# Dense contexts of both heads copied out of PSUM and inverted on VectorE, with the bias rows and output projections of the first block moved

## The chip, the cores and the metric

The kernel runs on the 8 cores of one Trainium2 chip. Each core works on one batch element of 2048 tokens, and the cores do not talk to each other. The metric is the device time in microseconds (us) of the slowest core. Times in the traces are of one profiled execution, on its slowest core (core 6).

## What is computed

A post-norm block: causal attention over all 2048 tokens with a relative factor on the scores, a layer norm, then two layers of windowed attention with a gated feed-forward, and a last layer norm. Cut to what matters here:

```python
# layer 0, dense attention: 16 heads of 64
scores = einsum(q, k) * rel_emb[clip(abs(i - j), 0, 16)]
attn = softmax(where(causal, scores, -inf) / 8)
x = layernorm(x + (attn @ v) @ Wo + bo)          # Wo: "OP" tasks, bo: "AB" tasks
for l in (0, 1):                                  # windowed attention, 8 heads, window 512
    h = shift_token(x); q, k, v = split(h @ wqkv[l])
    x = x + local_attention(rotary(l2norm(q)), rotary(l2norm(k)), v) @ wo[l]
    h = layernorm(shift_token(x)); a, g = split(h @ w1[l] + b1[l])
    x = x + (a * gelu(g)) @ w2[l] + b2[l]
return layernorm(x)
```

## The kernel before

**Dense stage.** The 16 heads are taken in 8 pairs. A pair has four rows, one for each block of 512 queries, and a row has 3, 7, 11 or 15 units (36 in a pair). A unit is one tile of 128 keys for both heads: TensorE makes the scores of both (`tensor_scores`, L632) into one of two PSUM tensors, VectorE multiplies the part near the diagonal (`vector_near`, L955), ScalarE takes the exponential of 128x1024 (`scalar_prob`, L1193), GpSimd masks diagonal tiles (L1412, L1416), and TensorE adds the context (`tensor_context`, L651) to the two banks of PSUM 2. The values are stored with 64 columns of ones beside them, so that the half of the bank that a head does not use holds its sum of exponentials. At a row's end ("CD" tasks) the context is divided by the sums: ScalarE takes Ln of the sums of either head (L1202) and Exp with scale -1 (L1206), and VectorE multiplies (L966) from PSUM into CTX. The next row's first context waits for that. Between the units stand the projections of the next pair (L590, L586), whose two banks VectorE empties (L902 and L903 for queries, L906 for keys, L909 for values), norms of the bias (L602, L918) and weight casts by DMA from GpSimd (L1437).

**First local block.** After the last pair comes block 0 of the local layers: eight query and key tiles (QK, L767; L775 and L779 turn and norm them; VectorE L1065, L1076, L1081, L1090; GpSimd L1487, L1492), 16 score tiles (S, L795, with Exp L1310 and mask L1503), contexts (AV, L813; the division is `vector_context`, L1099 to L1110), and the output (WO, L828). Then come the shifted layer norm (ST, AP: L1124 to L1136), its turn (TN, L741, with L1329 on ScalarE) and the feed-forward (F, L857), which is nearly all TensorE. Into block 0 are woven the 32 output projections of the dense stage (OP, L718), two to a chunk of 128 tokens; VectorE adds them to the input rows (L1040, L1042) once a DMA from GpSimd has added the bias row `bo` to these (AB, L1429); then the layer norm follows (L1050 to L1058, L1262) and a store (L1O, L1600). The input rows of chunks 0 to 11 lie in the X tensors (loads LDA), those of 12 to 15 in three buffers S3 (loads LDS, L1592), of which the first is used twice.

**What sets the order.** `timeline()` gives each task a place in one list, and each engine runs its own tasks strictly in that order, each with its waits. A number in `put` is a place in the list, not a time. `LDF` are the 256 KB loads of feed-forward weights on SyncE's queue (L1637), ten buffers deep; the first waits until the last OP has read the memory they share. `LDB` loads the bias `b2`, which GpSimd adds (L1514) ahead of the column task of the next block (L1479).

## Time and profile before

| | us |
|---|---|
| median of 3 runs (lowest to highest) | 2140.57 (2133.98 to 2341.44) |
| the profiled execution | 2138.64 |
| its span on core 6, the slowest | 2136.9 |
| spans of the eight cores | 2109.9 to 2136.9 |
| mean granted TensorE clock | 0.962 of 2.4 GHz |
| busy over the span: PE, ACT, DVE, POOL | 88%, 48%, 42%, 27% |

The span runs from the first to the last instruction of a core, and the execution's own time is 1.7 us more. PE is TensorE, PEld its weight loads, DVE VectorE, ACT ScalarE, POOL GpSimd, SP SyncE. The shares are means over stages with different limits.

### The profile page before, as it was taken

How to read it: one execution, taken by the hardware profiler on the slowest of the kernel's cores; microseconds unless marked ns; L12 is line 12 of the kernel's file. 1: busy time of each engine (PE TensorE's matmuls, PEld its weight loads, DVE VectorE, ACT ScalarE, POOL GpSimd, SP SyncE). 2: the span in 40 equal slices, each digit the busy share in tenths (PEclk: the TensorE clock that was granted, in tenths of full speed). 3: DMA queues.
4: the chain of work that ended last, by engine and by line, in shares of the span. 5: the costliest groups of instructions: out<-in, count | busy, mean ns of one | idle time of the engine just before them, and what ended most of it. 6: DMA issues, size and time to landing. Idle time of an engine off the chain costs nothing.

```text
span 2136.9 us, 30399 instructions; the slowest of 8 cores (2109.9 to 2136.9 us)
## 1 busy us (share of the span) xinstructions
PE 1872.4 (88%) x9153; PEld 807.2 (38%) x9336; DVE 905.4 (42%) x1488; ACT 1030.9 (48%) x1265; POOL 578.8 (27%) x615
## 2 busy tenths in 40 slices
PE   6888886787866599999989999999998999999896
PEld 2333332222322333443443344345344434434442
DVE  2444442444377053425435343552535534354422
ACT  0578786887732247137424713713643471373310
POOL 3333333331240233214223321312412322131100
PEclk9999998998988699999999999999999999999998
DMA  8233657334283755886886775457347445634753
GB/s 128 50 60 60 99 85 143 50 60 104 82 214 109 172 148 145 203 195 158 194 195 194 164 208 177 153 183 205 119 143 229 133 134 171 194 103 116 202 153 99
DMA packets 118382, 306.14 MB, mean 143 GB/s; under 512 B 15698, under 2 KB 20562, under 8 KB 115508
## 3 DMA queue, kind: packets, MB, share of 16 engines
q1 hardware_dynamic: 105156, 232.22, 34.9%
q0 software_dynamic: 13072, 71.97, 21.6%
q8 instruction: 84, 1.38, 0.3%
q14 instruction: 70, 0.57, 0.1%
HBM read 325.75 MB, written 67.63 MB: 184 GB/s over the span
## 4 chain that ended last, share of the span: by engine, by line
PE 67%; ACT 10%; DVE 8%; DMA 7%; issue 7%; SPq 0%; POOL 0%; ACTq 0%; DVEq 0%; POOLq 0%
PE PS L857 23%; PE PS L878 10%; PE PS L767 5%; PE PS L651 5%; DMA M<-wfB 4%; PE PS L632 3%; PE PS L590 3%; PE PS L813 3%; PE PS L755 3%; PE PS L828 2%; ACT M L1193 2%; PE PS L741 2%; PE PS L586 2%; PE PS L795 2%; ACT M L1202 2%
## 5 line engine op out<-in xcount | busy, mean ns | idle before, releaser
L857 PE MATMUL PS<-M 128*128 128x512 bf16 (+1 forms) x2676 | 657.3, 385 | 33.9 <-DMA M<-wfB 25.2
L857 PEld LDWEIGHTS PS<-M 128*128 128x128 bf16 (+1 forms) x2752 | 260.7, 99 | 340.0 <-issue 75.4
L1193 ACT ACTIVATE M<-PS,DS 128x1024 bf16<-128x1024 f32 (+1 forms) x288 | 297.5, 1062 | 105.4 <-DVE PS L955 75.3
L878 PE MATMUL PS<-M 128*128 128x512 bf16 x1374 | 335.8, 381 | 2.2 <-issue 0.3
L1145 DVE SCALAR_TENSOR_TENSOR M<-PS,COL,M 128x512 bf16<-128x512 f32 (+1 forms) x176 | 131.0, 748 | 390.8 <-PE PS L857 317.5
L1503 POOL TENSOR_TENSOR M<-M,MSK 128x256 bf16<-128x256 bf16 (+1 forms) x152 | 140.1, 922 | 329.2 <-ACT M L1310 328.8
L1310 ACT ACTIVATE M<-PS,LMX 128x1024 bf16<-128x1024 f32 (+3 forms) x152 | 158.8, 1045 | 118.8 <-PE PS L795 118.3
L878 PEld LDWEIGHTS PS<-M 128*128 128x128 bf16 (+1 forms) x1408 | 136.3, 98 | 167.3 <-issue 31.2
L651 PE MATMUL PS<-M 128*128 128x512 bf16 (+3 forms) x622 | 163.3, 364 | 16.0 <-POOL M L1412 12.3
L1487 POOL TENSOR_TENSOR M<-M 128x512 bf16<-128x512 bf16 x64 | 71.4, 1120 | 388.5 <-DVE M L1065 331.3
L590 PE MATMUL PS<-M 128*128 128x512 bf16 x493 | 142.3, 395 | 25.4 <-DMA M<-xB 17.9
L632 PE MATMUL PS<-M 64*128 64x512 bf16 (+7 forms) x880 | 113.9, 311 | 57.4 <-ACT M L1193 56.3
L1514 POOL TENSOR_TENSOR M<-M 128x1024 f32<-128x1024 f32 x32 | 74.2, 2349 | 278.7 <-DVE M L1136 278.7
L1341 ACT ACTIVATE M<-PS,COL 128x512 f32<-128x512 f32 (+1 forms) x176 | 114.0, 685 | 71.5 <-PE PS L857 70.5
L767 PE MATMUL PS<-M 128*128 128x512 bf16 x505 | 122.9, 383 | 6.1 <-DVE M L1076 4.7
L1316 ACT ACTIVATE RSL<-MVL,DS 128x4 f32<-128x4 f32 x8 | 2.4, 298 | 249.3 <-DVE MVL L1127 249.3
L741 PE MATMUL PS<-EYE,M 128*128 128x128 f32 x512 | 82.7, 288 | 40.4 <-DVE M L1136 28.4
L955 DVE TENSOR_TENSOR PS<-PS,GNT 128x288 f32<-128x288 f32 (+1 forms) x96 | 53.0, 553 | 112.2 <-PE PS L632 111.7
L632 PEld LDWEIGHTS PS<-M 64*128 64x128 bf16 x880 | 34.0, 94 | 175.9 <-issue 175.8
L1161 DVE TENSOR_TENSOR M<-M,PS 128x512 f32<-128x512 f32 x64 | 42.1, 688 | 133.3 <-PE PS L878 133.3
L1412 POOL TENSOR_TENSOR M<-M,MSK 128x256 bf16<-128x256 bf16 x64 | 43.8, 684 | 188.1 <-ACT M L1193 187.7
L795 PE MATMUL PS<-M 64*128 64x512 bf16 (+1 forms) x448 | 57.9, 307 | 41.9 <-ACT M L1310 41.6
(109 smaller groups left out, 2222.0 us busy)
## 6 DMA issues: line engine op xcount, KB each, us to landing
M<-wfB SPq DMA_DIRECT2D x520, 256.0 KB, 3.3
wfB<-wfH POOLq DMA_DIRECT2D x64, 512.0 KB, 7.2
M<-wlB SPq DMA_DIRECT2D x64, 512.0 KB, 4.3
wlB<-wlH POOLq DMA_DIRECT2D x16, 512.0 KB, 6.2
M<-boH POOLq DMA_DIRECT2D x16, 512.0 KB, 11.3
...
```

The lines of the kernel that those rows point to most:

```text
L590: mm = e.matmul(k.gbank(g), w, v.XB[:, c, 512 * t.i:512 * t.i + 512], start=c == 0, stop=c == 7)
L632: mm = e.matmul(s[:, 512 * h + lo:512 * h + hi], v.K[p % 2][rows, 128 * piece.c:128 * piece.c + 128], q[rows, at:at + hi - lo], start=True ...
L651: mm = e.matmul(k.bank(2, h)[:, piece.q:piece.q + piece.hi - piece.lo], v.V[p // 4][:, piece.c, p % 4, 64 * h:64 * h + 128], v.A[:, n % 7, ...
L741: mm = e.transpose(k.gbank(g)[:, 128 * i:128 * i + 128], src, k.EYE[:, :])
L767: mm = e.matmul(k.gbank(g), w[:, c, side, :], v.HT[:, c, tok:tok + 512], start=c == 0, stop=c == 7)
L857: mm = e.matmul(out, w[:, c, 0:rows], v.HN[n % 2][:, c, :], start=c == 0, stop=c == 7)
L878: mm = e.matmul(k.bank(i // 2, i % 2), v.MC[0:rows, kk, 128 * i:128 * i + 128], w[0:rows, kk % 2, :], start=kk == 0, stop=kk == 21)
L1145: e.scalar_tensor_tensor(v.MC[0:rows, kk, :], k.bank(in_bank(u) // 2, in_bank(u) % 2)[0:rows, :], k.COL[0:rows, n // 4, kk:kk + 1], v.G[kk ...
L1193: e.activation(v.A[:, n % 7, :, lo:512], s[:, :, lo:512], AF.Exp, bias=v.bias[p % 2][:, u.qt:u.qt + 1]).then_inc(*k.s.prob.tick(n))
L1310: e.activation(a[:, :, lo:hi], k.ps[2][:, :].rearrange("p (h t) -> p h t", h=2)[:, :, lo:hi], AF.Exp, bias=k.LMX[:, 4 + l:5 + l], scale=8. ...
L1341: e.activation(v.G[kk % 2][lo:hi, :], k.bank(in_bank(u) // 2, in_bank(u) % 2)[lo:hi, :], AF.Gelu, bias=k.COL[lo:hi, n // 4, 22 + kk:23 + k ...
L1503: e.tensor_tensor(a, a, mask, op=ALU.mult).then_inc(*k.s.smask.tick(q))
```

## The change

At a row's end VectorE now does all the work, in four steps. Step 0 copies both banks whole to SBUF (OUT), and the copies alone free the banks. Step 1 turns the sums in 32x32 blocks, step 2 clamps, inverts and turns back, step 3 multiplies from the copies. It is the method of `vector_context`, but from SBUF. ScalarE has no part in it. The list puts the next row's first context 2.4 places behind instead of 3.0. In the list, the bias rows AB of chunks 0 to 5 come later and spread out, those of chunks 6 to 15 behind the QK tasks; S3 has a fourth buffer, in the memory of `b2`, so that `LDB` waits for the last store from it. The output projections of chunks 6 to 15 stand one place apart and all ahead of the shifted norm. The first ten `LDF` stand right behind the last WO task. The first turn (TN) waits for one store, not three.

```diff
-ROW_GAP = 3.0
+ROW_GAP = 2.4
...
-            for i in range(2):
-                put(context + 0.1 + i, "CD", n, i)
+            for i in range(4):
+                put(context + (0.1, 1.4, 2.3, 3.1)[i], "CD", n, i)
...
+    start = FIRST_LOCAL
     for ch in range(12):
-        put(D0 + 4 * NU + 6 + ch if ch < 6 else ended + 0.3 + 0.1 * ch, "AB", 0, ch)
-    start = FIRST_LOCAL
-    for j in range(3):
+        put(D0 + 4 * NU + 30 + 8 * ch if ch < 6 else start + 28.3 + 0.6 * (ch - 6), "AB", 0, ch)
+    for j in range(4):
         put(start + 25, "LDS", 0, 12 + j)
-        put(start + 25.5, "AB", 0, 12 + j)
-    put(start + 46.6, "LDS", 0, 15)
-    put(start + 46.7, "AB", 0, 15)
+        put(start + 34.3 + 0.6 * j, "AB", 0, 12 + j)
     for ch in range(16):
...
-            elif ch < 15:
-                at = start + 22.05 + 1.5 * (g - 12)
             else:
-                at = start + 54 + 2 * (g - 30)
+                at = start + 33 + g - 12
             put(at, "OP", 0, ch, dh)
...
-    put(start + 47, "LDB", 0)
+    put(start + 57.2, "LDB", 0)
...
-            put(base + s - 9, "LDF", n, s)
+            put(base + s - 9 if n or s >= 10 else FIRST_LOCAL + 53.4 + 0.1 * s, "LDF", n, s)
...
+    v.OUT = [k.at(207888, 512, F32), k.OUT[:, :]]
...
-    v.S3 = [k.at(57344 + 4096 * j, 1024, F32) for j in range(3)]
+    v.S3 = [k.at(off, 1024, F32) for off in (57344, 61440, 65536, 182288)]
...
-        e.wait_ge(*k.s.norm.at(p if u.qt else p - 1, u.qt - 1 if u.qt else 3, 1))
+        e.wait_ge(*k.s.outd.at(n - 1, 1))
...
 def vector_dense_context(k, e, v, n, step):
+    p, qt = n // NU, UNITS[n % NU].qt
     if step == 0:
-        return
-    p, qt = n // NU, UNITS[n % NU].qt
-    for h in range(2):
-        own, sums = slice(64 * h, 64 * h + 64), slice(64 - 64 * h, 128 - 64 * h)
-        e.wait_ge(*k.s.inv.at(n, h))
-        e.tensor_tensor(v.CTX[own, p, 512 * qt:512 * qt + 512], k.bank(2, h)[own, :], v.INV[sums, :],
-                        op=ALU.mult).then_inc(*k.s.norm.tick(p, qt, h))
+        e.wait_ge(*k.s.ctxd.at(n))
+        if n >= NU:
+            e.wait_ge(*k.s.norm.at(p if qt else p - 1, qt - 1 if qt else 3, 1))
+        for h in range(2):
+            e.tensor_copy(v.OUT[h], k.bank(2, h)).then_inc(*k.s.outd.tick(n, h))
+    elif step == 1:
+        for h in range(2):
+            sums = slice(64 - 64 * h, 128 - 64 * h)
+            e.wait_ge(*k.s.outd.at(n, h))
+            e.transpose(v.TS[sums, :], v.OUT[h][sums, :]).then_inc(*k.s.ts.tick("d", p, qt, h))
+    elif step == 2:
+        cols = v.TS.rearrange("p (c j) -> p c j", j=32)[:, :, 0:1]
+        e.wait_ge(*k.s.ts.at("d", p, qt, 1))
+        e.tensor_scalar(cols, cols, 1e-30, None, op0=ALU.max).then_inc(*k.s.rc.tick("d", p, qt, 0))
+        e.wait_ge(*k.s.rc.at("d", p, qt, 0))
+        e.reciprocal(k.RC[:, :], cols.rearrange("p c j -> p (c j)")).then_inc(*k.s.rc.tick("d", p, qt, 1))
+        e.wait_ge(*k.s.rc.at("d", p, qt, 1))
+        e.transpose(v.INV, k.RC[:, :].unsqueeze(2).to_broadcast([128, 16, 32])).then_inc(*k.s.iv.tick("d", p, qt))
+    else:
+        e.wait_ge(*k.s.iv.at("d", p, qt))
+        for h in range(2):
+            own, sums = slice(64 * h, 64 * h + 64), slice(64 - 64 * h, 128 - 64 * h)
+            e.tensor_tensor(v.CTX[own, p, 512 * qt:512 * qt + 512], v.OUT[h][own, :], v.INV[sums, :],
+                            op=ALU.mult).then_inc(*k.s.norm.tick(p, qt, h))
...
-def scalar_inverse(k, e, v, n):
-    p, qt = n // NU, UNITS[n % NU].qt
-    e.wait_ge(*k.s.ctxd.at(n))
-    for h in range(2):
-        sums = slice(64 - 64 * h, 128 - 64 * h)
-        e.activation(v.TS[sums, :], k.bank(2, h)[sums, :], AF.Ln, bias=v.tiny[sums]).then_inc(*k.s.inv_ln.tick(n, h))
-    for h in range(2):
-        sums = slice(64 - 64 * h, 128 - 64 * h)
-        e.wait_ge(*k.s.inv_ln.at(n, h))
-        e.activation(v.INV[sums, :], v.TS[sums, :], AF.Exp, scale=-1.0).then_inc(*k.s.inv.tick(n, h))
...
-        elif t.kind == "CD":
-            if t.i == 0:
-                scalar_inverse(k, e, d, t.n)
...
     if t.n == 0 and t.i == 0:
-        e.wait_ge(*k.s.st_s0.at(15))
+        e.wait_ge(*k.s.st_s0.at(12))
+    elif t.n == 1 and t.i == 0:
...
-    if ch == 15:
-        e.wait_ge(*k.s.st_s0.at(12))
-    e.dma_start(out=v.S3[(ch - 12) % 3], in_=k.xN[128 * ch:128 * ch + 128, :]
-                ).then_inc(*(k.s.ld_s0, k.s.ld_s1, k.s.ld_s2)[(ch - 12) % 3].tick(ch))
+    e.dma_start(out=v.S3[ch - 12], in_=k.xN[128 * ch:128 * ch + 128, :]
+                ).then_inc(*(k.s.ld_s0, k.s.ld_s1, k.s.ld_s2, k.s.ld_s3)[ch - 12].tick(ch))
...
 def sync_bias(k, e, v, n):
     if n == 0:
-        e.wait_ge(*k.s.prob.at(NG - 1))
+        e.wait_ge(*k.s.st_s3.at(15))
     else:
```

VectorE at the end of the last row of the third pair and into the fourth, before: L966 is the multiply of a row's end, L955 the near factors, L902 and L903 empty a query bank.

```order
L955 TENSOR_TENSOR PS<-PS,GNT 128x2x144
L902 TENSOR_SCALAR M<-PS 128x512
L903 TENSOR_SCALAR M<-PS,DS 128x512
L966 TENSOR_TENSOR M<-PS,M 64x512 x2
L902 TENSOR_SCALAR M<-PS 128x512
L903 TENSOR_SCALAR M<-PS,DS 128x512
L955 TENSOR_TENSOR PS<-PS,GNT 128x2x144
```

The same place in the change, from one row's copies (L964) to its multiplies (L982); L953, L900 and L901 are the old L955, L902 and L903.

```order
L964 COPY M<-PS 128x512
L964 COPY OUT<-PS 128x512
L953 TENSOR_TENSOR PS<-PS,GNT 128x2x144
L900 TENSOR_SCALAR M<-PS 128x512
L901 TENSOR_SCALAR M<-PS,DS 128x512
L969 STREAM_TRANSPOSE M<-M 64x512
L969 STREAM_TRANSPOSE M<-OUT 64x512
...
L973 TENSOR_SCALAR M<-M 128x16
L975 RECIPROCAL RC<-M 128x16
L977 STREAM_TRANSPOSE M<-RC 128x512
...
L982 TENSOR_TENSOR M<-M 64x512
L982 TENSOR_TENSOR M<-OUT,M 64x512
```

Two instructions became nine, and a near factor and two emptyings of query banks stand between them (a second pair of each is left out). The next row's copies follow right behind the multiplies.

GpSimd from the fifth query or key tile of block 0 on, before: L1429 adds a bias row, L1487 and L1492 serve a tile, L1503 is a mask.

```order
L1492 TENSOR_TENSOR M<-M 128x512
L1429 DMA M<-boH 128x1024 x2
L1487 TENSOR_TENSOR M<-M 128x512
L1492 TENSOR_TENSOR M<-M 128x512
L1429 DMA M<-boH 128x1024 x4
L1487 TENSOR_TENSOR M<-M 128x512
```

The same queue in the change, from the last tile on (L1489, L1494 and L1505 are the old L1487, L1492 and L1503, L1431 the bias row):

```order
L1489 TENSOR_TENSOR M<-M 128x512
L1494 TENSOR_TENSOR M<-M 128x512
L1505 TENSOR_TENSOR M<-M,MSK 128x2x128 x5
L1431 DMA M<-boH 128x1024
L1505 TENSOR_TENSOR M<-M,MSK 128x2x128
L1431 DMA M<-boH 128x1024 x2
L1505 TENSOR_TENSOR M<-M,MSK 128x2x128
L1431 DMA M<-boH 128x1024 x3
L1505 TENSOR_TENSOR M<-M,MSK 128x2x128 x2
```

The bias rows stand behind all eight tiles, among the masks of the sixth to ninth score tile.

SyncE from the last shifted rows of block 0 on, before: L1600 stores, L1645 to L1659 shift rows, L1621 loads weights of the next block, L1637 is LDF.

```order
L1645 DMA M<-M 112x512
...
L1659 DMA M<-M 1x16x32
L1600 DMA x1spill<-M 128x1024
L1621 DMA M<-wlB 128x2048 x3
L1637 DMA M<-wfB 128x1024
L1569 DMA M<-TrigH 128x2048
L1637 DMA M<-wfB 128x1024 x20
```

And in the change (L1609 is LDB, L1571 the old L1569):

```order
L1645 DMA M<-M 112x512
...
L1659 DMA M<-M 1x16x32
L1637 DMA M<-wfB 128x1024 x9
L1600 DMA x1spill<-M 128x1024
L1637 DMA M<-wfB 128x1024
L1600 DMA x1spill<-M 128x1024
L1609 DMA M<-b2H 128x1024
L1621 DMA M<-wlB 128x2048 x3
L1571 DMA M<-TrigH 128x2048
L1637 DMA M<-wfB 128x1024 x11
```

Ten loads of feed-forward weights now stand ahead of the last two stores, of 1.5 MB of the next block's weights and of the 1 MB table.

## Rows read from the trace of the kernel before

**Rows 1.** Busy time by stage; columns: stretch, length, then busy us by engine, clock, DMA.

```profile
169.40:228.40 59.00, 52.04 (x290) 18.80 (x295) 25.48 (x48) 47.64 (x54) 21.41 (x27) 1.00 0.37 63
...
472.70:546.00 73.30, 55.58 (x273) 19.99 (x279) 26.54 (x54) 54.30 (x68) 15.84 (x21) 0.81 0.38 98
...
615.00:681.10 66.10, 53.04 (x232) 21.45 (x236) 50.04 (x94) 26.28 (x43) 13.01 (x18) 0.90 0.52 147
728.90:1300.00 571.10, 534.85 (x2592) 245.38 (x2645) 230.18 (x358) 249.62 (x299) 157.00 (x161) 0.98 0.71 181
```

**Rows 2.** What PE waited for, 60 to 560 us: total, times, longest.

```profile
PE PS L632 <- ACT M L1193: 56.3, 46, 3.3
PE PS L651 <- POOL M L1412: 12.3, 7, 10.2
PE PS L590 <- DVE M L906: 5.7, 3, 2.0
```

**Rows 3.** One row's end in order of time: start, length, instructions, idle before.

```profile
250.55 1.39 ACT L1202 ACTIVATE M<-PS,DS 64x512 f32<-64x512 f32 x2
251.97 1.28 ACT L1206 ACTIVATE M<-M 64x512 f32<-64x512 f32 x2
...
253.96 0.40 PE L632 MATMUL PS<-M 64*128 64x144 bf16 x4 [1.18 <-ACT M L1193]
```

**Rows 4.** Busy time in the two rows at a pair's start (the fourth pair), as Rows 1.

```profile
250.60:258.10 7.50, 6.16 (x39) 2.44 (x38) 4.90 (x9) 6.27 (x9) 4.71 (x6) 1.00 1.06 174
258.10:269.00 10.90, 9.11 (x53) 3.41 (x52) 6.05 (x11) 8.64 (x10) 4.50 (x6) 1.00 1.02 129
```

**Rows 5.** VectorE by form over the whole span: count, busy, mean ns of one.

```profile
L1110 DVE TENSOR_TENSOR M<-PS,M 64x512 bf16<-64x512 f32 x64 | 44.1, 689 | 4.4
L966 DVE TENSOR_TENSOR M<-PS,M 64x512 bf16<-64x512 f32 x64 | 44.1, 689 | 38.9 <-ACT M L1206 37.4 <-issue 0.3
L1106 DVE STREAM_TRANSPOSE M<-RC 128x512 f32<-128x512 f32 x32 | 22.8, 711 | 3.4
L906 DVE CAST M<-PS 128x512 bf16<-128x512 f32 x32 | 22.1, 691 | 29.7 <-PE PS L590 29.1
```

**Rows 6.** One whole division of a local context on VectorE, as Rows 3.

```profile
624.85 1.46 DVE L1099 STREAM_TRANSPOSE M<-PS 64x512 f32<-64x512 f32 x2
...
627.88 1.41 DVE L1110 TENSOR_TENSOR M<-PS,M 64x512 bf16<-64x512 f32 x2
```

**Rows 7.** The instructions of L1090: ns min/median/max.

```profile
L1090 DVE SCALAR_TENSOR_TENSOR M<-M x64: 676/681/7435, 586.8 to 1897.0; 128x512 bf16<-128x512 f32 x64
```

**Rows 8.** PE from 585 us to the feed-forward, as Rows 3.

```profile
582.27 0.38 PE L775 MATMUL PS<-M,PRM 128*128 128x512 bf16 x1
...
585.88 0.38 PE L775 MATMUL PS<-M,PRM 128*128 128x512 bf16 x1
...
613.85 0.59 PE L775 MATMUL PS<-M,PRM 128*128 128x512 bf16 x1 [1.65 <-DVE M L1076]
...
696.74 1.94 PE L741 MATMUL PS<-EYE,M 128*128 128x128 f32 x8 [12.19 <-DVE M L1136]
702.31 1.94 PE L741 MATMUL PS<-EYE,M 128*128 128x128 f32 x8 [3.62 <-ACT M L1329]
709.88 1.47 PE L857 MATMUL PS<-M 128*128 128x512 bf16 x3 [1.87 <-DMA M<-wfB]
728.90 1.92 PE L857 MATMUL PS<-M 128*106 128x512 bf16 x4 [15.23 <-DMA M<-wfB]
```

**Rows 9.** POOL: the first bias rows (AB) of block 0.

```profile
599.86 1.80 POOL L1429 DMA_DIRECT2D M<-boH  x2 [9.35 <-DMA M<-xN]
```

**Rows 10.** L1429, all 16 bias rows: from issue to landing.

```profile
DMA to landing us min/median/max: 5.6/11.3/15.8
```

**Rows 11.** POOL: the bias `b2` added behind block 0.

```profile
696.77 9.26 POOL L1514 TENSOR_TENSOR M<-M 128x1024 f32<-128x1024 f32 x4 [20.68 <-DVE M L1136]
```

**Rows 12.** Busy time in the stretch behind the stall at 325 us, as Rows 1.

```profile
356.20:379.70 23.50, 17.35 (x90) 5.61 (x93) 5.91 (x14) 18.45 (x22) 5.66 (x8) 0.85 0.39 68
```

More of the change, by code:

```diff
@@ L161 @@
     "init", "nw", "sqd", "rb", "prod", "bias_ln", "bias_e", "biasd", "qraw", "dones",
-    "score", "near", "prob", "tri", "ctxd", "norm", "inv_ln", "inv",
+    "score", "near", "prob", "tri", "ctxd", "norm", "outd",
     "op", "opr", "stat1", "rs1_ln", "rs1", "nmr", "ap1",
@@ L569, in x_chunk @@
 def x_chunk(k, v, ch):
-    return k.X[ch // 4][:, ch % 4, :] if ch < 12 else v.S3[(ch - 12) % 3]
+    return k.X[ch // 4][:, ch % 4, :] if ch < 12 else v.S3[ch - 12]
 def tensor_project(k, e, v, t):
@@ L789, in tensor_local_scores @@
     else:
-        e.wait_ge(*k.s.norm.at(7, 3, 1))
+        e.wait_ge(*k.s.outd.at(NG - 1, 1))
     for part in score_tiles(b)[t.j]:
@@ L1036, in vector_out @@
         else:
[L1037 removed]
+            e.wait_ge(*(k.s.ld_bs0, k.s.ld_bs1, k.s.ld_bs2, k.s.ld_bs3)[t.i - 12].at(t.i))
     xc = x_chunk(k, v, t.i)[:, 512 * t.j:512 * t.j + 512]
@@ L1426, in gpsimd_bias_rows @@
     else:
-        e.wait_ge(*(k.s.ld_s0, k.s.ld_s1, k.s.ld_s2)[(ch - 12) % 3].at(ch))
-        done = (k.s.ld_bs0, k.s.ld_bs1, k.s.ld_bs2)[(ch - 12) % 3]
+        e.wait_ge(*(k.s.ld_s0, k.s.ld_s1, k.s.ld_s2, k.s.ld_s3)[ch - 12].at(ch))
+        done = (k.s.ld_bs0, k.s.ld_bs1, k.s.ld_bs2, k.s.ld_bs3)[ch - 12]
     e.dma_start(out=x_chunk(k, v, ch), in_=k.boH, accum_op=ALU.add).then_inc(*done.tick(ch))
@@ L1671, in sync_reload @@
         if n == 3:
-            e.wait_ge(*k.s.st_s0.at(15))
+            e.wait_ge(*k.s.st_s0.at(12))
             e.wait_ge(*k.s.st_s1.at(13))
             e.wait_ge(*k.s.st_s2.at(14))
+            e.wait_ge(*k.s.st_s3.at(15))
         if n < 7:
@@ L1722, in build_program @@
         k.ONE, k.RBT = sb("ONE", [128, 128], BF16), sb("RBT", [128, 16], BF16)
+        k.OUT = sb("OUT", [128, 512], F32)
         k.COL, k.ROW = sb("COL", [128, 2, 64], F32), sb("ROW", [128, 2, 128], F32)
```

3 lines of the change are left out of this document (1 added, 2 removed), and 3 rows, old and new, of the table DMA_SIGNALS.

## The prediction

> **What bounds the kernel now.** I read the busy time by stage first. From 729 us on the stages of feed-forward work beside attention keep TensorE busy for 535 of 571 us, and the change does not touch them [rows 1]. I take the rest, from 729 us to the end, to move as a block. What can move lies before: the dense stage to 585 us, and the first local block.
>
> In the dense stage TensorE is busy 52.0 of 59.0 us in an early pair and VectorE 25.5; ScalarE has 47.6 [rows 1]. The table of TensorE's waits from 60 to 560 us says what fills its gaps: 56.3 us for ScalarE's exponentials, 12.3 for a mask of GpSimd, 10.2 of them at once, and 5.7 for a bank that VectorE should have emptied [rows 2]. The order of time at one row's end shows how the first comes about. Ln and Exp of the sums keep ScalarE from 250.55 to 253.25, two exponentials queue behind, and TensorE is late by 1.18 us with its next scores [rows 3]. The 5.7 us are of the same kind: VectorE's L966 waits for ScalarE (37.4 us in all), and L906 queues behind it [rows 5].
>
> In block 0 the time before 696.74 is set by VectorE, busy for 50.0 of 66.1 us in front of the layer norm [rows 1], with one jam ahead of it: GpSimd waits 9.35 us for input rows with the tiles' work queued behind [rows 9]. After it TensorE waits 12.19 us for the shifted norm, 3.62 us at the turn, and 1.87 and 15.23 us for feed-forward weights [rows 8].
>
> **The change part by part.**
>
> **Row ends, what goes.** 128 activations leave ScalarE: 2.7 us at each of 32 rows [rows 3]. All that TensorE waits there, 56.3 + 5.7 = 62.0 us [rows 2], could go.
>
> **Row ends, what comes.** The local division is the same chain and takes 629.29 - 624.85 = 4.4 us [rows 6]. Two copies of 128x512 from PSUM come ahead; L906 is the nearest row at 691 ns alone, and back to back they step by about 0.65, so 1.3 us. A row end costs VectorE 5.7 us where two L966 cost 1.4 [rows 5]: 4.3 more. For a whole pair that is 25.5 + 17 = 42.7 of 59 us [rows 1], which fits. At a pair's start it does not. The two rows there take 7.5 + 10.9 = 18.4 us, TensorE busy 15.3 and VectorE 10.95 [rows 4]. With two divisions more, VectorE needs 19.6 us plus hand-overs, because query emptyings and near factors fall there too, and the copies of the second row stand behind the multiplies of the first. So VectorE becomes the bound in those two rows, with 19.9 where there were 18.4. Of the 62.0 us I leave 3.0 in each of seven such starts and add 1.5: 7 x 4.5 = 31. At the other two rows of a pair (26 units of 36) VectorE has room, the copies take 1.5 us and the list leaves 2.4 places, so I let those waits go whole. Net gain **31 us**. Bounds: 62 where the overload is absorbed by the two score tensors, and 0 where VectorE, now in the path of near factor and exponential, is as late everywhere as ScalarE was.
>
> VectorE's copies wait for the row's last context, and near factors and bank emptyings queue behind them; who waits for those is ScalarE and then TensorE. The matmul of that context is at most two units off, so the wait itself is cheap.
>
> Does reading from SBUF make the four instructions shorter? L1106 reads SBUF at 711 ns and L1099 reads PSUM at 0.73 [rows 5, 6]; L1090, with both tensors in SBUF, has a median of 681 against 689 for L966 [rows 5, 7]. It does not. The Trainium skill, in "VectorE: DVE Perf Modes", section "The TRN2 errata", puts a fixed 58 cycles on SBUF sources and 120 on PSUM sources; by it each of the four would be an estimated 65 ns shorter, some 8 us of VectorE over 32 rows. The rows say 0 to 8 ns, and the sum stays as it is.
>
> **The stall at 325 us.** Before, GpSimd waits there for 3 MB of input rows with masks queued behind, and TensorE stands 10.2 us [rows 2]. The bias rows now come 24 places later, and 59 us for 36 places [rows 1] make that some 39 us, four times the wait. The six issues stay but spread out. Gain **10.2 us**; bounds 8 and 10.2, since an issue can still delay a mask a little.
>
> **The clock.** After such waits the granted clock is low: 0.85 in the 23.5 us after the stall, 0.81 over 73.3 us from 473 us on [rows 1, 12]. A mean of 0.81 is 38% of the time at 1.2 GHz, 0.85 is 30%: 28 + 7 us, in which matmuls fill some 27 us and would fill 13.5 at 2.4 GHz. Fewer waits give half of that back: **6.5 us**, bounds 0 and 13.5.
>
> **Block 0 up to the turn.** The tiles ran at 3.6 us each while nothing was in their way (582.27 to 585.88); the last five took 28.0 us [rows 8]. With GpSimd free they need 18, and 4.3 for the longer row end: 5.7 us sooner at least. In the jam one VectorE instruction even lasted 7.4 us [rows 7], beside GpSimd's DMA issues, and that goes with it. Then come six score tiles without projections beneath. I take 1.8 us for each, an estimate for one exponential after the other with TensorE between them, so the first projection starts near 618. The bias rows are now issued at 610 to 618 and land 11.3 us later [rows 10], so VectorE's first add waits until about 629. Behind it is what VectorE did from 615 to 681 us, 50.0 us [rows 1], less two local divisions (8.8) and with the last chunk of the dense output besides (3, an estimate from three instructions of 0.7 and small ones): 44.2. From 681.1 to the turn went 15.6 us with that chunk in it, so 12.6 now. The turn starts at 629 + 44.2 + 12.6 = 686 where it was 696.74: **10.5 us**. Bounds: 0 (bias rows landing after 15.8 us, VectorE at the old pace) and 18.
>
> **Turn and weights.** The 3.62 us were for stores out of the reused buffer; they go. The 17.1 us for weights go too: the ten loads are issued at the last projection, near 672, ahead of 2.5 MB that stood before them, and 2.6 MB at 180 GB/s, the rate of the next stage [rows 1], are 14 us. They are in before 690, and the first feed-forward task comes at 696. What is late next is GpSimd: `b2` is now loaded behind the last store, so that 9.26 us of adds [rows 11] end at about 701, and the column of block 1, which the next turn needs, is behind them. That costs 3.5. Net **17.2 us**; bounds 5 and 21.
>
> The sum: 31 + 10.2 + 6.5 + 10.5 + 17.2 = 75.4. The profiled execution took 2138.64, of which 2136.9 is the span, and is 1.9 under the median. 2138.6 - 75.4 = 2063.2; I forecast **2063 us**.
>
> **The rivals.**
>
> A. *VectorE takes ScalarE's place at every row.* It stands between score and exponential for all diagonal tiles, and at pair starts it is over its capacity. For it speaks 42.7 us of 52 needed by TensorE; against it that 26 of 36 units lie where it has room. Row ends gain 0 and the clock 0: 2063 + 37.5 = 2101. Chance 0.14.
>
> B. *Block 0 keeps its time.* The ten bias rows all go out together, and stores, bias rows and weights meet. For it speaks the wait for all six before the first add. The two terms of block 0 shrink from 27.7 to 10: 2081. Chance 0.17.
>
> C. *More than forecast.* The two score tensors absorb pair starts and the clock stays up: 31 and 7 us more, and five in block 0: 2020 to 2045, say 2035. Chance 0.17.
>
> D. *Slower: the multiplies are held by GpSimd.* L982 reads two tensors of SBUF, as L1090 does, which once lasted 7.4 us and has a mean of 798 ns against a median of 681 [rows 7]. L966, with one of its tensors in PSUM, has a mean of 689 [rows 5]. There are 64 of them, among squares, masks and DMA issues that keep GpSimd busy for 21 of 59 us [rows 1]. If they lasted 4 us in the mean, 3.3 more, and half of it reached TensorE, 106 us would be lost and 75 gained: 2170. It decides from a mean of about 3 us. Against it: one such event in 64. Chance 0.03. The Trainium skill says in "GPSIMD Engine Reference", section "Specifications", that GpSimd's SBUF interfaces are shared with VectorE, with contention for instructions that read two SBUF tensors; the one long L1090 agrees with that.
>
> That the change does not do what it says is not to be feared for the row ends; for LDF it could be, if the first load waited for stores ahead of it, but in the new order only one store stands between the shifted rows and it. That is in B.
>
> **How the numbers follow.** The forecast has 0.49, with a range of its own of 2050 to 2075. The range 2030 to 2106 takes in A and B and most of C. 2% of the median, about what a measurement of this kernel can tell from no change, is the line at 2097.8: the forecast, B and C lie below, A mostly above. Faster by over 2%: 0.86; within 2%: 0.11; slower: 0.03.
>
> **What would show it.** In the new profile L1202 and L1206 are gone and TensorE's wait for the exponentials is 20 to 35 us; VectorE is busy 42 to 44 us in a pair, and rows at a pair's start take 19 to 20 us; the row of seven units that held the stall of 10.2 us takes 11 us, as its like does [rows 4]. The first turn begins 55 to 60 us sooner than 696.74 (48 of it from the dense stage), and no wait for wfB over 2 us follows. I am wrong if VectorE's instructions last longer than 0.8 us in the mean, if TensorE waits for copies at every row, or if the stage after 729 us changes its length.

## The result and the profile after

The changed kernel takes 2154.16 us in the median of four runs (2152.42 to 2155.60), and its ratio to the kernel before is 1.0085, with a 95% interval of 1.0063 to 1.0106. It is some 18 us slower where 75 us of gain were forecast. The profiled execution took 2152.42 us and its slowest core is core 7, with a span of 2150.8 us. Executions in which the cores of one die ran at a lower clock than the others are left out of every number here and below.

To see where the time goes I split each profiled execution at four events: the start of the last exponential of the dense stage, of the last scaled tile of block 0 (L1106, before L1090), of the first turned tile (L1331, before L1329) and of the first GELU, counted from the load of its table. The numbers are differences between the medians of these times over the eight cores, in us.

| | last exponential at | to the last tile | to the turn | to the first GELU |
|---|---|---|---|---|
| before | 576.8 | 43.0 | 80.2 | 28.5 |
| changed | 597.4 | 42.4 | 89.7 | 16.5 |

The dense stage is 20.6 us longer although its stall is gone, block 0 loses 8.9, and only the start of the feed-forward gains, 12.0 us. Behind it little moved: the median core is 17.5 us late at the first GELU and 18.4 at its end, the slowest one 16.0 and 13.9. Busy time by stage in the profile after (stretch, length, busy us by engine, clock, DMA), one early pair, the two rows at the next pair's start, the stretch of the last pair that answers to the one from 472.70 before, the late part of block 0, and a stretch as long as the last one before, which answer to [rows 1, 4]:

```profile
196.60:261.50 64.90, 56.03 (x297) 19.00 (x295) 41.33 (x75) 37.49 (x39) 22.05 (x29) 0.95 0.42 66
261.50:270.80 9.30, 7.45 (x47) 2.91 (x46) 8.87 (x15) 4.04 (x5) 4.71 (x7) 1.00 1.00 159
270.80:285.70 14.90, 10.41 (x53) 3.33 (x50) 10.81 (x18) 6.66 (x7) 5.36 (x8) 0.83 0.70 114
495.50:570.00 74.50, 60.02 (x305) 21.10 (x305) 45.66 (x88) 48.58 (x58) 16.29 (x21) 0.89 0.37 96
641.00:710.80 69.80, 53.42 (x228) 22.09 (x229) 44.84 (x85) 21.49 (x36) 18.54 (x24) 0.84 0.62 159
742.10:1313.20 571.10, 534.51 (x2646) 242.83 (x2644) 230.40 (x358) 250.70 (x301) 163.34 (x168) 0.99 0.71 182
```

A pair takes 64.9 us instead of 59.0, and the two rows at its start 24.2 instead of 18.4. VectorE's 41.33 us in a pair and 19.7 in the two rows are what was forecast; it is not the amount of work that was wrong. What TensorE and ScalarE waited for, 60 to 560 us (total, times, longest), against [rows 2]; the last line is ScalarE in the kernel before:

```profile
PE PS L630 <- ACT M L1209: 60.6, 52, 3.6
PE PS L649 <- POOL M L1418: 10.3, 18, 0.9
PE PS L649 <- DVE OUT L964: 3.0, 3, 1.1
```

```profile
ACT M L1209 <- DVE PS L953: 183.1, 91, 5.5
ACT M L1193 <- DVE PS L955: 73.2, 79, 11.7
```

TensorE waits for exponentials as long as before, though ScalarE has lost 2.7 us of work a row. ScalarE itself now waits 183.1 us for near factors; it was 73.2 us before. VectorE in row 1 of the fourth pair, from one near factor to the next (start, length, instructions, idle before):

```profile
273.44 0.72 DVE L953 TENSOR_TENSOR PS<-PS,GNT 128x544 f32<-128x544 f32 x1
274.19 0.71 DVE L969 STREAM_TRANSPOSE M<-M 64x512 f32<-64x512 f32 x1
274.93 0.70 DVE L969 STREAM_TRANSPOSE M<-OUT 64x512 f32<-64x512 f32 x1
275.57 0.64 DVE L900 TENSOR_SCALAR M<-PS 128x512 bf16<-128x512 f32 x1
276.14 0.72 DVE L901 TENSOR_SCALAR M<-PS,DS 128x512 bf16<-128x512 f32 x1
276.79 0.90 DVE L973 TENSOR_SCALAR M<-M 128x16 f32<-128x16 f32 x1
277.80 0.26 DVE L975 RECIPROCAL RC<-M 128x16 f32<-128x16 f32 x1
278.16 0.71 DVE L977 STREAM_TRANSPOSE M<-RC 128x512 f32<-128x512 f32 x1
278.98 0.69 DVE L982 TENSOR_TENSOR M<-M 64x512 bf16<-64x512 f32 x1
279.69 0.69 DVE L982 TENSOR_TENSOR M<-OUT,M 64x512 bf16<-64x512 f32 x1
280.41 0.47 DVE L953 TENSOR_TENSOR PS<-PS,GNT 128x288 f32<-128x288 f32 x1
```

Nine instructions stand between the two near factors, 6.2 us in which no diagonal tile can go on to its exponential. ScalarE and TensorE over the same place, and the clock in three stretches, of which the last is the 5.5 us behind the hole:

```profile
280.97 2.70 ACT L1209 ACTIVATE M<-PS,DS 128x512 bf16<-128x512 f32 x3 [4.60 <-DVE PS L953]
```

```profile
281.80 0.61 PE L630 MATMUL PS<-M 64*128 64x512 bf16 x2 [3.09 <-ACT M L1209]
```

```profile
268.00:276.00 8.00, 4.99 (x30) 1.72 (x29) 7.63 (x13) 3.87 (x4) 2.67 (x4) 1.00 1.12 169
276.00:280.50 4.50, 2.68 (x16) 0.82 (x14) 4.12 (x8) 0.37 (x1) 1.66 (x2) 1.00 0.30 56
280.50:286.00 5.50, 4.00 (x14) 1.14 (x14) 1.90 (x5) 3.81 (x4) 1.47 (x3) 0.51 0.57 95
```

The hole of 3.09 us costs twice. Behind it the granted clock is 0.51, so that TensorE runs near its lower level of 1.2 GHz for the rest of the row. In the pair above TensorE is busy 56.03 us at a clock of 0.95, and before the same work took 52.04 at 1.00 [rows 1]: up to 4.0 of the 5.9 us that a pair lost are slower matmuls. (The profile before holds 290 matmuls of the pair and this one 297; a pair of h2 below, with 297 on record at a clock of 1.00, has 53.60 us, which leaves 2.4.)

In block 0, VectorE's steps of the last division stand among the tiles' work, and the first add of an output projection waits for its bias rows; the turn follows late, the weights are there in time:

```profile
667.80 1.28 DVE L1058 TENSOR_TENSOR M<-M,PS 128x512 f32<-128x512 f32 x2 [9.93 <-DMA M<-boH]
```

```profile
611.74 3.54 PE L765 MATMUL PS<-M 128*128 128x512 bf16 x8 [2.73 <-DVE M L1092]
...
618.92 3.36 PE L765 MATMUL PS<-M 128*128 128x512 bf16 x8 [2.22 <-DVE M L1092]
...
729.91 1.94 PE L739 MATMUL PS<-EYE,M 128*128 128x128 f32 x8 [14.15 <-DVE M L1152]
738.51 1.02 PE L855 MATMUL PS<-M 128*128 128x512 bf16 x4 [1.23 <-ACT M L1331]
748.05 0.94 PE L739 MATMUL PS<-EYE,M 128*128 128x128 f32 x4 [4.20 <-ACT M L1272]
```

TensorE's waits for wfB of [rows 8] are gone. The 4.20 us at 748.05 are the column behind GpSimd's adds of `b2`, which the prediction had.

### The profile page after: what moved, and what is told of

Same layout as the page of the kernel before. It is cut to its first block, busy times and chain, and to the rows that moved or that the text cites. A ratio compares the mean times of both kernels' runs of the same rounds, so it can differ in the third digit from the quotient of the medians.

```text
span 2150.8 us, 30770 instructions; the slowest of 8 cores (2134.3 to 2150.8 us)
## 1 busy us (share of the span) xinstructions
PE 1903.6 (89%) x9336; PEld 806.6 (38%) x9336; DVE 1030.1 (48%) x1712; ACT 947.4 (44%) x1137; POOL 582.8 (27%) x615
## 4 chain that ended last, share of the span: by engine, by line
PE 65%; DVE 13%; issue 8%; ACT 7%; DMA 4%; POOL 2%; SPq 0%; DVEq 0%; ACTq 0%; POOLq 0%
PE PS L855 23%; PE PS L876 10%; PE PS L765 6%; PE PS L649 4%; PE PS L588 3%; PE PS L811 3%; PE PS L630 3%; PE PS L753 3%; PE PS L826 3%; DMA M<-wfB 2%; PE PS L739 2%; ACT M L1209 2%; PE PS L584 2%; PE PS L793 2%; DVE PS L953 1%
## 5 line engine op out<-in xcount | busy, mean ns | idle before, releaser
L855 PE MATMUL PS<-M 128*128 128x512 bf16 (+1 forms) x2752 | 662.4, 384 | 13.9 <-DMA M<-wfB 9.0
L876 PE MATMUL PS<-M 128*128 128x512 bf16 (+1 forms) x1408 | 340.1, 381 | 0.0
L1505 POOL TENSOR_TENSOR M<-M,MSK 128x256 bf16<-128x256 bf16 (+1 forms) x152 | 140.9, 927 | 324.9 <-ACT M L1311 324.6
L649 PE MATMUL PS<-M 128*128 128x512 bf16 (+3 forms) x640 | 174.6, 368 | 17.9 <-POOL M L1418 10.3
L588 PE MATMUL PS<-M 128*128 128x512 bf16 x512 | 151.8, 406 | 20.3 <-DMA M<-xB 18.6
L1489 POOL TENSOR_TENSOR M<-M 128x512 bf16<-128x512 bf16 x64 | 66.8, 1043 | 370.4 <-DVE M L1081 304.2
L765 PE MATMUL PS<-M 128*128 128x512 bf16 x512 | 127.0, 391 | 8.9 <-DVE M L1092 7.9
L739 PE MATMUL PS<-EYE,M 128*128 128x128 f32 x512 | 81.3, 284 | 42.4 <-DVE M L1152 30.1
L1081 DVE CAST M<-PS 128x512 bf16<-128x512 f32 x64 | 44.3, 692 | 118.6 <-PE PS L765 118.6
L1115 DVE STREAM_TRANSPOSE M<-PS 64x512 f32<-64x512 f32 x64 | 45.7, 714 | 108.9 <-PE PS L811 108.7
```

The costliest lines, as they stand in the source:

```text
L588: mm = e.matmul(k.gbank(g), w, v.XB[:, c, 512 * t.i:512 * t.i + 512], start=c == 0, stop=c == 7)
L649: mm = e.matmul(k.bank(2, h)[:, piece.q:piece.q + piece.hi - piece.lo], v.V[p // 4][:, piece.c, p % 4, 64 * h:64 * h + 128], v.A[:, n % 7, ...
L739: mm = e.transpose(k.gbank(g)[:, 128 * i:128 * i + 128], src, k.EYE[:, :])
L765: mm = e.matmul(k.gbank(g), w[:, c, side, :], v.HT[:, c, tok:tok + 512], start=c == 0, stop=c == 7)
L855: mm = e.matmul(out, w[:, c, 0:rows], v.HN[n % 2][:, c, :], start=c == 0, stop=c == 7)
L876: mm = e.matmul(k.bank(i // 2, i % 2), v.MC[0:rows, kk, 128 * i:128 * i + 128], w[0:rows, kk % 2, :], start=kk == 0, stop=kk == 21)
```

## The experiments

The times are medians of three to ten runs, of two for f3. The kernel before stood at 2133.5, 2134.9, 2135.2 and 2137.1 us in the four sets, so the ratios are what to compare. The last four columns are the stages as above, from one execution each; kernels that share the code of a stage agree there (e1 and f4 both end the dense stage at 565.2). The kernel before was profiled in an execution some 3 us over these medians, so the stages promise a little more than the ratios give.

| kernel | us | ratio to before, 95% interval | last exponential at | to the last tile | to the turn | to the GELU |
|---|---|---|---|---|---|---|
| e1, moves alone | 2118.0 | 0.9935 [0.9906, 0.9963] | 565.2 | 33.7 | 88.9 | 16.0 |
| e2, division alone | 2165.1 | 1.0141 [1.0117, 1.0166] | 602.4 | 47.5 | 79.6 | 22.9 |
| e3, six bias rows | 2130.7 | 0.9979 [0.9959, 0.9999] | 568.2 | 42.7 | 81.2 | 27.0 |
| e4, weights early | 2124.3 | 0.9944 [0.9917, 0.9972] | 576.2 | 42.5 | 77.6 | 18.2 |
| f1, steps apart | 2120.4 | 0.9939 [0.9917, 0.9961] | 564.8 | 41.6 | 87.1 | 16.6 |
| f2, inverse on ScalarE | 2102.3 | 0.9862 [0.9834, 0.9890] | 546.5 | 35.1 | 88.6 | 16.7 |
| f3, rows closer | 2134.7 | two runs | 577.4 | 35.1 | 89.5 | 16.6 |
| f4, scattered | 2127.5 | 0.9965 [0.9945, 0.9985] | 565.2 | 33.7 | 97.8 | 17.5 |
| g1, scattered on f2 | 2112.7 | 0.9887 [0.9850, 0.9924] | 546.6 | 35.2 | 98.2 | 19.6 |
| g2, f2 with gap 3.0 | 2117.8 | 0.9908 [0.9882, 0.9934] | 565.1 | 35.7 | 88.6 | 17.4 |
| g3, row 0 apart | 2129.0 | 0.9974 [0.9955, 0.9994] | 571.0 | 41.9 | 89.2 | 17.0 |
| g4, row 3 on ScalarE | 2100.9 | 0.9834 [0.9796, 0.9873] | 547.8 | 35.2 | 88.6 | 17.6 |
| h1, bunch, early bias | 2112.2 | 0.9885 [0.9832, 0.9938] | 567.2 | 39.0 | 78.0 | 17.0 |
| h2, g4 with earlier bias | 2092.4 | 0.9790 [0.9746, 0.9834] | 549.2 | 35.8 | 81.5 | 16.9 |

### The two halves of the change

**e1.** All hunks of the diff but those on `CD`, OUT and `outd`, and

```diff
 ROW_GAP = 3.0
```

> The kernel before with all that the change moves (bias rows, projections in order, four buffers, early feed-forward weights, late b2) and with the old division on ScalarE and rows 3.0 units apart. Theory T: the new division on VectorE costs some 33 us in the dense stage and what block 0 lost (10 us), and the moves save the stall of 10 us, 10 us up to the turn and 17 to 19 us at the turn: 2098 to 2104. Rival M: block 0's loss is the moves' own (six chunks' projections and their bias rows behind the score chain), so only 10 + 19 - 10 is saved: 2117 to 2121. Rival N: the moves are worth nothing without the new division: 2135 to 2142.

The ratio gives 14 us of gain, and the median, 2118.0, lies in the range of rival M, which had 19; theory T, with 34 to 40, is out. A part of block 0's loss is indeed the moves' own. The stages say which: the dense stage ends 11.6 us sooner, the tiles take 9.3 less and the GELU comes 12.5 nearer, as expected, but 8.7 us are lost between the last tile and the turn. The stages sum up to 24.7 us where the ratio has 14; the profiled run of e1 was the fastest of its seven, and over all of them the medians over cores differ by 15.0 us.

**e2.** Those hunks alone, with

```diff
-ROW_GAP = 3.0
+ROW_GAP = 2.4
```

> The kernel before with only the new division (copies, inverse and products on VectorE, rows 2.4 units apart); every load, bias row and projection stays where it was. Theory T: the dense stage loses 33 us against rows that are not stalled, of which the stalled row may hide up to 7, and block 0 some more behind the last division: 2165 to 2180. Rival: the loss in the changed kernel's dense stage came from the bias rows that were moved into it (GpSimd's issues taking VectorE's port), then this one is at 2138 to 2148.

The division by itself costs 1.4%, 30 us. Of that 25.6 are in the dense stage and 4.5 in the tiles of block 0. Row 0 of a pair mostly takes 9.3 us and row 1 14.0 to 15.6, as in the changed kernel (17.1 where the stall is), so GpSimd's moved bias rows have no visible share. With e1 it adds up: 30 - 14 = 16, and the whole change measured 18.

**e3.** One number pair:

```diff
-        put(D0 + 4 * NU + 6 + ch if ch < 6 else ended + 0.3 + 0.1 * ch, "AB", 0, ch)
+        put(D0 + 4 * NU + 30 + 8 * ch if ch < 6 else ended + 0.3 + 0.1 * ch, "AB", 0, ch)
```

> The kernel before with the first six bias-row transfers 24 to 64 units later and 8 units apart, nothing else. Theory T: the stall of 10.2 us at 325 us is theirs and goes: 2127 to 2130 against 2138. Rival: the stall moves with them to where they are issued: 2136 to 2141.

The stall is theirs and goes; in the median core the dense stage ends 8.6 us sooner. Of the kernel's time only 0.2%, 4.5 us, is seen. The stall is not the same on every core. In the kernel before, core 6 had the longest, 10.2 us [rows 2], the middle of the eight is 8.1, and core 0 had the shortest, 5.9:

```profile
PE PS L651 <- POOL M L1412: 8.2, 7, 5.9
```

**e4.** `LDF`, `LDB` and the four S3 buffers as changed; the bias rows are early as before, and the projections are scattered, now up to the last chunk:

```diff
-            elif ch < 15:
+            else:
                 at = start + 22.05 + 1.5 * (g - 12)
-            else:
-                at = start + 54 + 2 * (g - 30)
```

> The kernel before with the fourth buffer for the last chunks, the first ten feed-forward weight blocks loaded in block 0 and b2's loads after the last store; projections stay spread out 1.5 units apart from unit 22, bias rows stay early. Theory T: the turn's waits for stores (17.1 us) and the b2 weight wait (3.6 us) go and 3.5 us of products are added: 2119 to 2122. Rival: the weights' transfers and the earlier last chunk slow block 0 by what the turn gains: 2134 to 2141.

(The 17.1 us named there were the wait for weights, the 3.6 the one for stores.) It gained 12 us by the ratio: the way from the turn to the GELU is 10.3 shorter, the one to the turn 2.6. The wait for weights in the kernel before, too, was longest on the slowest cores: 17.1 us on core 6 [rows 8] and 17.2 on core 2, 14.7 in the middle of the eight, and 8.9 on core 0:

```profile
PE PS L857 <- DMA M<-wfB: 8.9, 2, 6.7
```

### Why the dense stage got longer

**f1.** The steps further apart in the list, nothing else:

```diff
-                put(context + (0.1, 1.4, 2.3, 3.1)[i], "CD", n, i)
+                steps = ((0.1, 2.1, 4.1, 6.1) if n == NG - 1 else (0.1, 3.1, 5.1, 7.1) if u.qt in (1, 2)
+                         else (0.1, 2.0, 3.4, 4.6) if u.qt == 0 else (0.1, 1.4, 2.3, 3.1))
+                put(context + steps[i], "CD", n, i)
```

The wait of the copies for the row before's products now stands in the first pair too.

> The changed kernel with the four steps of the division further apart where the next row leaves room: 3 units each in rows 1 and 2 of a pair, up to 4.6 units in row 0; row 3, whose successor is 3.3 units long, stays as it is; the last division is spread to 6 units. Theory Q (near factors queue behind a solid block of 5.7 us of VectorE work): the block is broken up, ScalarE's 188 us of waits for near factors shrink by a third, and 8 to 15 us come back: 2139 to 2146. Rival C (VectorE simply has too much to do at a pair's start, wherever its steps stand): the dense stage keeps its length, 2150 to 2157. A third way, slower: the products come later and hold the next copies, 2158 or more.

Theory Q's mechanism holds, and its size was too small: 31 us come back by the ratios (34 by the medians) with the same instructions in another order. ScalarE's wait for near factors falls from 183.1 to 143.8 us (a fifth, not a third), TensorE's for exponentials from 60.6 to 43.4. That f1 is faster than the kernel before is owed to the moves: e1, with the same moves and the old division, has 0.9935, and its dense stage ends at 565.2 us, that of f1 at 564.8. In pieces, the division on VectorE costs nothing there, and it brings nothing yet.

**g3.** The same for row 0 alone:

```diff
-                put(context + (0.1, 1.4, 2.3, 3.1)[i], "CD", n, i)
+                steps = (0.1, 2.0, 3.4, 4.6) if u.qt == 0 else (0.1, 1.4, 2.3, 3.1)
+                put(context + steps[i], "CD", n, i)
```

> The changed kernel with the division's steps further apart in row 0 of each pair only (0.1, 2.0, 3.4 and 4.6 units behind its last context instead of 0.1, 1.4, 2.3 and 3.1); rows 1 to 3 and the last division as changed. Row 1, which follows, took 14.9 us in the changed kernel, 11.1 to 11.5 with steps apart everywhere. If the block of VectorE work at that one place is the dear one: 7 times 3.5, some 25 us less than 2154, so 2127 to 2133. If rows 1 and 2 shared in the gain of 33: 2135 to 2145.

One row in four carries 24 of the 31 us. The order of time on VectorE in g3 at the same place of the program, cut to the near factors and where the inverse and the products now stand (L954 is L953 of the changed kernel, L974 is L973, L983 is L982):

```profile
263.57 0.72 DVE L954 TENSOR_TENSOR PS<-PS,GNT 128x544 f32<-128x544 f32 x1
...
266.93 0.45 DVE L954 TENSOR_TENSOR PS<-PS,GNT 128x288 f32<-128x288 f32 x1
267.30 0.54 DVE L974 TENSOR_SCALAR M<-M 128x16 f32<-128x16 f32 x1
...
268.93 0.17 DVE L954 TENSOR_TENSOR PS<-PS,TBL 128x32 f32<-128x32 f32 x1
269.13 0.69 DVE L983 TENSOR_TENSOR M<-M 64x512 bf16<-64x512 f32 x1
```

Near factors now come 3.4 us apart, not 7.0. ScalarE waits 0.96 and 1.03 us where it waited 4.60, the row takes 11.1 us instead of 14.9, and the clock stays up. The same pair in g3, busy time as in [rows 1]:

```profile
191.35:251.70 60.35, 52.96 (x291) 18.64 (x295) 40.89 (x76) 37.61 (x39) 22.12 (x29) 1.00 0.45 70
```

VectorE does 40.89 us as in the changed kernel, TensorE needs 52.96 us instead of 56.03. Of the 4.6 us between the two pairs up to 3.1 are the clock (291 matmuls are on record here, 297 there). Row 0 itself still takes 9.3 us in both, where it took 7.5 before [rows 4]: row 3's division falls into it, and row 0 is so short that these steps cannot be moved apart.

**f2.** Copies and products on VectorE, the inverse on ScalarE, from the copies. The steps move too, against the changed kernel (first two lines); `scalar_inverse` comes back as it was before, with the other three lines:

```diff
-                put(context + (0.1, 1.4, 2.3, 3.1)[i], "CD", n, i)
+                put(context + (0.1, 0.6, 1.4, 2.6)[i], "CD", n, i)
...
+        e.wait_ge(*k.s.outd.at(n, h))
-        e.activation(v.TS[sums, :], k.bank(2, h)[sums, :], AF.Ln, bias=v.tiny[sums]).then_inc(*k.s.inv_ln.tick(n, h))
+        e.activation(v.TS[sums, :], v.OUT[h][sums, :], AF.Ln, bias=v.tiny[sums]).then_inc(*k.s.inv_ln.tick(n, h))
```

> The changed kernel with copies and products on VectorE but the inverse of the sums back on ScalarE (Ln and Exp, from the copies): VectorE has 2.9 us at a row end instead of 5.7, ScalarE its 2.7 again. Both theories on VectorE say that pair starts go back from 24 us to 18 to 20 and the dense stage gives back most of its 21 us: 2125 to 2138. Rival S (two passes over the bank, by whichever engine, are what costs; the row end's chain is longer with a copy in front): 2148 or more. If it comes out under the kernel with the moves alone (2119), the copies are worth having for the earlier free bank.

It is 2102, better than either theory had. Only the copies, 1.3 us, are left between the last context and the next row's first; ScalarE's Ln and Exp lie beside work that no longer waits for them. What the closer steps alone are worth was not taken apart. A pair takes 56.2 us, under the 59.0 of before, with ScalarE as busy as it was:

```profile
185.40:241.60 56.20, 52.61 (x291) 18.63 (x295) 32.09 (x55) 47.91 (x55) 22.94 (x29) 1.00 0.48 75
```

**f3.** e1 with the closer rows:

```diff
-ROW_GAP = 3.0
+ROW_GAP = 2.4
```

> All moves of the change with the old division, as in the first experiment, and rows 2.4 units apart instead of 3.0. If the gap is free to shrink: 3 to 8 us less than that kernel's 2119 (mean of undisturbed runs). If the bank is not free sooner, the contexts of the next row are written earlier in TensorE's order and it waits for them at each row end (0.6 units of 1.6 us, 32 times, up to 30 us): 2125 to 2150.

With the old division closer rows make the dense stage 12.2 us longer than in e1 (577.4 against 565.2): TensorE now waits 14.7 us for the products' release of the bank (60 to 560 us):

```profile
PE PS L648 <- DVE M L963: 14.7, 9, 3.3
```

**g2** is f2 with the old distance:

```diff
-ROW_GAP = 2.4
+ROW_GAP = 3.0
```

> The kernel with the inverse on ScalarE (2102), rows 3.0 units apart again instead of 2.4. If its gain comes from contexts that may start sooner because copies free the bank: 5 to 15 us slower, 2107 to 2117. If it comes from the copies alone, with the order of TensorE's work indifferent: 2100 to 2105.

With the copies in place closer rows are worth 15 us by the medians and 10 by the ratios, as expected, and 18.6 in the dense stage. The gap and the copies belong together; either alone gains nothing in the dense stage (g2 ends it at 565.1, e1 at 565.2).

**g4.** VectorE's division with the steps of f1 in rows 0 to 2; in row 3, the last one included, the inverse on ScalarE as in f2:

```diff
+        elif t.kind == "CD":
+            if t.i == 1 and UNITS[t.n % NU].qt == 3:
+                scalar_inverse(k, e, d, t.n)
```

> Rows 0 to 2 of each pair divided on VectorE with steps apart, row 3 (and so the last division, ahead of block 0) with its inverse on ScalarE, copies and products on VectorE everywhere. From the row lengths: row 0 goes from 9.3 to about 7 us (7 times 2.3), block 0's tiles get back some 7 us, against the all-VectorE kernel with steps apart (2121): 2096 to 2102, which ties with or beats the inverse on ScalarE throughout (2102). If ScalarE's freedom in rows 0 to 2 is worth anything, it is under 2100.

It ties with f2: 0.9834 against 0.9862, intervals overlapping. Row 0 takes 6.6 to 7.2 us and block 0's tiles 35.2 instead of 41.6. What row 3's division on VectorE costs in both places is thus shown; what ScalarE's freedom in the other rows is worth is not measurable here.

### Why block 0 gained nothing

**f4**, on e1, and **g1**, on f2, where the projections of chunks 6 to 11 stand 1.5 apart and those of 12 to 15, with their bias rows, stay behind the scores. The lines of f4:

```diff
-                at = start + 33 + g - 12
+                at = start + 25.05 + 1.3 * (g - 12)
...
-        put(D0 + 4 * NU + 30 + 8 * ch if ch < 6 else start + 28.3 + 0.6 * (ch - 6), "AB", 0, ch)
+        put(D0 + 4 * NU + 30 + 8 * ch if ch < 6 else start + 19.9 + 0.1 * (ch - 6), "AB", 0, ch)
...
-        put(start + 34.3 + 0.6 * j, "AB", 0, 12 + j)
+        put(start + 26.3 + 0.6 * j, "AB", 0, 12 + j)
```

> The first experiment (all moves, old division) with the projections of chunks 6 to 15 spread out again, from unit 25 on, 1.3 apart, and their bias rows issued right behind the last tile's square on GpSimd (unit 19.9) instead of behind the scores. Theory B (block 0 gained 9.3 us by freeing GpSimd and lost 8.7 by making the projections wait for late bias rows and run in a bunch): keeps the first and gets the second back, 2108 to 2112. Rival: bias rows at this place hold the masks of the scores, or the projections slow the tail; 2117 to 2122.

> The kernel with the inverse on ScalarE (2102), and the projections of chunks 6 to 11 from unit 25 on, 1.5 apart, their bias rows issued right behind the last tile's square; chunks 12 to 15 and their bias rows, which wait for input rows, stay behind the scores. Theory B (the first try at this failed because four bias rows waited for input rows in front of GpSimd's masks; without that the 8.7 us lost by bunched projections come back): 2093 to 2098. Rival: what is given to the scores' time is taken from the tail, 2100 to 2106.

Both lost 9 to 10 us against their base in front of the turn, so scattering the projections does not bring the time back. They do not yet clear the bunch, as the adds now came ahead of their bias rows: in the list of VectorE's waits in g1, 580 to 690 us, it stood 18.6 us in one piece for these, with local divisions queued behind:

```profile
DVE M L1047 <- DMA M<-boH: 18.6, 1, 18.6
```

**h1.** e1 with the bias rows of chunks 6 to 11 back at their early place, the bunch kept.

```diff
-        put(D0 + 4 * NU + 30 + 8 * ch if ch < 6 else start + 28.3 + 0.6 * (ch - 6), "AB", 0, ch)
+        put(D0 + 4 * NU + 30 + 8 * ch if ch < 6 else ended + 0.3 + 0.1 * ch, "AB", 0, ch)
```

> The kernel with the moves alone, with the bias rows of chunks 6 to 11 back at their old early place (GpSimd waits for input rows ahead of the tiles again); projections stay in a bunch behind the scores. From the last tile to the turn the kernel before took 80.2 us and the moves 88.9 (medians over cores). Theory L (the late bias rows cost it: VectorE stands 9.5 us for them before its first add): back to 79 to 82 us there, while the tiles lose their 9.3 again, the whole equal to the moves alone, near 2119. Theory P (the bunched projections cost it): 87 to 90 us there, the whole at 2126 to 2130.

From last tile to turn it takes 78.0 us instead of 88.9, with the bunch kept: theory L, and my theory that the bunch cost the time has fallen. The tiles lost 5.3 and not 9.3, so h1 is also faster than e1 in the median, 2112.2, though the intervals overlap.

**h2.** g4 with the bias rows behind the tiles and ahead of the scores:

```diff
-        put(D0 + 4 * NU + 30 + 8 * ch if ch < 6 else start + 28.3 + 0.6 * (ch - 6), "AB", 0, ch)
+        put(D0 + 4 * NU + 30 + 8 * ch if ch < 6 else start + 19.9 + 0.1 * (ch - 6), "AB", 0, ch)
```

> The best kernel so far (row 3's inverse on ScalarE, 2101) with the bias rows of chunks 6 to 11 issued right behind the last tile's square on GpSimd, 8.4 units earlier, and the projections left in their bunch behind the scores. Theory L: VectorE's wait of 9.5 us in front of the first add shrinks to under 3 and the tiles keep their time: 2093 to 2096. Theory P: no change, 2099 to 2103, or some slower where GpSimd's issues delay masks.

2092.4, ratio 0.979: some 62 us under the changed kernel and 45 under the one before. VectorE's wait for bias rows, in the same view, is down to 3.8 us:

```profile
DVE M L1065 <- DMA M<-boH: 3.8, 1, 3.8
```

The last tile is 81.5 us from the turn instead of 88.6. (As ratios, g4 and h2 have intervals that overlap.) The run says that the early issue works in the bunch; how far each of its parts brought the 7.1 us was not taken apart.

## Why the prediction was wrong

**Row ends: +31 forecast, -32 measured** (last exponential 597.4 against 565.2 in e1, which differs in the division alone). This is the step that failed. It counted VectorE's work at a pair's start and let the longer of two sums set the rows' length, 19.9 us. The sum was right, 19.7 us, and the rows took 24.2. TensorE, ScalarE and VectorE hand each diagonal tile on in turn with two score tensors between them, so the distance between two near factors in VectorE's queue counts, not its load (f1 and g3 show that it is the order; with more than two score tensors nothing was run). The order printed ahead of the prediction shows the steps with the near factors between them. The sentence that the other rows' waits "go whole" failed as well: row 3 takes 22.1 us as before, row 2 18.6 against 18.5. The lower bound of 0 excluded a loss, on the reason that VectorE would be at worst as late as ScalarE was. The profile shows it later: 5.7 us of work against 2.7.

**The stall: +10.2 forecast**, 8.6 in the median core (e3; 11.6 in e1), and 4.5 of the kernel's time. The mechanism was right, and the size was taken from the slowest core, where the stall was longest (5.9 to 10.2 us over the eight, 8.1 in the middle).

**The clock: +6.5 forecast, and it went the other way.** The waits that were to vanish were replaced by longer ones at seven pair starts. In the first three full pairs, where the clock had been 1.00, it was 0.95; 2.4 to 4.0 us a pair. Where the term was taken from it did rise: from 0.81 to 0.89 in the last pair's stretch, and from 0.85 to 0.92 in the pair with the stall. From 60 us to the last exponential the median core had 0.95 before and 0.94 in the change. The loss is part of the 32.

**Block 0: +10.5 forecast, -8.9 measured.** The moves brought 9.3 us in the tiles (e1); with the bias rows of chunks 6 to 11 back among the tiles 5.3 of them are lost again (h1), and where the other 4.0 come from was not taken apart. What these bias rows do there is not only the wait for input rows that the prediction had. It took the L1090 of 7.4 us for one event in 64. On each of the eight cores of the kernel before, one or two VectorE instructions of the tiles that read two tensors of SBUF (L1081, L1090) last 3.5 to 7.5 us, which makes 3.0 to 7.5 us a core over their usual 0.7 or 0.8; h1 has them again, and e1 and the changed kernel, whose bias rows stand behind the tiles, have no VectorE instruction over 2.5 us between 60 and 700 us. On core 6, with GpSimd's issues and TensorE's wait behind it:

```profile
602.65 7.43 DVE L1090 SCALAR_TENSOR_TENSOR M<-M 128x512 bf16<-128x512 f32 x1
...
603.15 4.19 POOL L1429 DMA_DIRECT2D M<-boH  x4
...
611.19 0.58 PE L775 MATMUL PS<-M,PRM 128*128 128x512 bf16 x1 [7.56 <-DVE M L1076]
```

Two costs were undersized. The last division took 8.7 of them back (42.4 against 33.7), where 4.3 had been set down: the steps stand in front of the rotations that TensorE waits for. And the adds came later: the prediction had 21 us from the last tile (608) to the first add behind it (629) and 57 from there to the turn; the median core of e1 took 26.5 and 62.4. The first of the two is the late bias rows: h1 takes 15.2 us there and h2 20.3, so that h1 gets back the 8.7 us lost against the kernel before whole, and h2 most of them. The second stays (62.9 in h1), and why it is over 57 is open.

**Turn and weights: +17.2 forecast, +12.0 measured.** Each wait named is gone and the new one is 4.2 us against 3.5. The size was again that of core 6: the weights' wait of 17.1 us is 14.7 in the middle of the eight cores, which makes 2.4 of the missing 5.2. The rest, beyond the 0.7 of the new wait, is open.

**The signs.** VectorE's 41.3 us a pair (42 to 44 forecast) and the quiet stage behind 742 us came as forecast. TensorE's wait for exponentials, 60.6 us, the rows at a pair's start, 24.2, the stalled row, 14.4, and the turn, 33 us later and not 55 to 60 sooner, did not. TensorE waited for copies three times, 3.0 us in all, not at every row. L982 reading OUT took 850 ns in the mean, over the 0.8 set as a limit, but no theory needs it: g3 has the same products and gains.

**The rivals.** A had the mechanism, VectorE in ScalarE's place, and priced it at 0 where it was -32. With that the stages say where the time went: row ends and clock -32.2, stall +11.6, block 0 -8.9, turn and weights +12.0, in all 17.5 us slower, and the median spans differ by 2141.2 - 2122.8 = 18.4. B was half right, block 0 and the turn together gained 3.1. C did not occur. D, a product held by GpSimd, did not either: the longest L982 took 1.5 us.
